# GpSimd makes the 16-bit high parts for four of eight pairs, VectorE copies two key projections

**Profile.** One profiled execution on the slowest core, in us unless ns is written; L12 is line 12 of the kernel. 1 busy time (PEld: TensorE's weight loads), 2 busy tenths in 40 slices (PEclk: granted clock), 3 DMA queues, 4 the chain that ended last, 5 costly groups with the idle time before them and its releaser, 6 DMA issues.

```text
span 1096.6 us, 33887 instructions
## 1 busy us (share of the span) xinstructions
PE 1048.1 (96%) x12889; PEld 842.7 (77%) x12889; DVE 928.6 (85%) x2185; ACT 1033.9 (94%) x1545; POOL 852.4 (78%) x784
## 2 busy tenths in 40 slices
PE   5789999999999999999999999999999999999987
PEld 4467787777787777787777788777787777787776
DVE  6988889888889888889888889888889888889872
ACT  4699999999999999999999999999999999999996
POOL 7677878887878887878887878887878887878763
PEclk9899999999999999999999999999999999999999
DMA  3344444344454334444334444434444334344341
GB/s 114 65 72 81 74 85 80 71 78 84 74 84 80 74 77 82 75 85 79 75 75 84 75 84 80 72 77 84 76 83 79 78 71 84 76 82 80 65 92 31
DMA packets 310487, 85.41 MB, mean 78 GB/s; under 512 B 282020, under 2 KB 309816, under 8 KB 310328
## 3 DMA queue, kind: packets, MB, share of 16 engines
q1 hardware_dynamic: 310328, 83.25, 39.8%
HBM read 11.09 MB, written 4.19 MB: 14 GB/s over the span
## 4 chain that ended last, share of the span: by engine, by line
PE 42%; ACT 38%; issue 11%; SPq 2%; DVE 2%; POOL 2%; DMA 2%; ACTq 0%; POOLq 0%
ACT clamped L597 11%; PE ps_scores L511 10%; ACT probs L604 9%; PE ps_aux L486 5%; PE ps_aux L431 4%; PE ps_y L559 4%; ACT L641 4%; ACT halves L612 4%; ACT L604 4%; PE ps_o L537 3%; PE ps_aux L433 3%; PE ps_aux L432 3%; ACT hid L641 3%; PE ps_o L539 2%; PE ps_o L538 2%
## 5 line engine op out<-in xcount | busy, mean ns | idle before, releaser
L973 POOL TENSOR_TENSOR probs_lo<-probs 128x1024 f16<-128x1024 f32 x256 | 485.1, 1895 | 208.1 <-ACT probs L604 208.1
L597 ACT ACTIVATE clamped<-ps_scores 128x1024 f32<-128x1024 f32 x256 | 265.9, 1039 | 24.9 <-PE ps_scores L511 20.9
L604 ACT ACTIVATE probs<-clamped 128x1024 f32<-128x1024 f32 x256 | 273.0, 1066 | 2.6
L763 DVE TENSOR_TENSOR halves<-ps_n,halves 128x512 f16<-128x512 f32 x256 | 174.9, 683 | 65.9 <-ACT halves L612 65.8
L537 PEld LDWEIGHTS ps_o<-v_hi,probs 128*128 128x128 bf16 x2048 | 183.9, 98 | 60.9 <-issue 58.4
L511 PE MATMUL ps_scores<-heads_T 64*128 64x256 f16 x3072 | 212.2, 271 | 11.8 <-ACT clamped L597 6.1
L537 PE MATMUL ps_o<-v_hi,probs 128*128 128x65 bf16 x2048 | 213.8, 195 | 5.5 <-POOL probs_lo L973 1.4
L538 PE MATMUL ps_o<-v_lo,probs 128*128 128x64 bf16 x2048 | 211.7, 193 | 0.0
L539 PE MATMUL ps_o<-v_hi,probs_lo 128*128 128x65 bf16 x2048 | 211.3, 194 | 0.0
L431 PE MATMUL ps_aux<-w_hi,xhT_hi 128*128 128x512 f32 x384 | 178.9, 466 | 19.3 <-ACT qk L628 6.8
L538 PEld LDWEIGHTS ps_o<-v_lo,probs 128*128 128x128 bf16 x2048 | 187.3, 98 | 0.0
(11 more groups left out here) (83 smaller groups left out, 1910.8 us busy)
## 6 DMA issues: line engine op xcount, KB each, us to landing
heads_T<-halves SPq DMA_TRANSPOSE x512, 2.5
x_in<-in_L_attn_tokens_dram SPq DMA_DIRECT2D x32, 128.0 KB, 2.4
x_res<-in_L_attn_tokens_dram SPq DMA_DIRECT2D x32, 128.0 KB, 2.3
out_dram<-y_sb SPq DMA_DIRECT2D x32, 128.0 KB, 2.0
sel_raw<-xn SPq DMA_DIRECT2D x192, 4.0 KB
qk<-in_L_attn_Wkv_dram SPq DMA_DIRECT2D x2, 512.0 KB, 5.6
qk<-in_L_attn_Wq_dram SPq DMA_DIRECT2D x1, 512.0 KB, 3.6
qk<-in_L_ffn_W_dram SPq DMA_DIRECT2D x2, 256.0 KB
```

The costliest lines, as they stand in the source:

```text
L597: nc.scalar.activation(clamped[:].rearrange("p j n -> p (j n)"), ps_scores[:].rearrange("p j n -> p (j n)"), ACT.Tanh).then_inc(clamp_done, 1)
L604: nc.scalar.activation(probs[:, pair % RING].rearrange("p j n -> p (j n)"), clamped[:].rearrange("p j n -> p (j n)"), ACT.Exp, bias=LIFT, ...
L973: g.tensor_tensor(probs_lo[:, buf].rearrange("p j n -> p (j n)"), probs[:, buf].rearrange("p j n -> p (j n)"), probs[:, buf].rearrange("p ...
```

**Starting point.**

- time, median of 3 runs: 1099.09 us (1098.5 to 1099.18)
- the profiled execution: 1098.77 us, span 1096.6 us
- TensorE (PE) busy: 1048.1 us, 96%
- ScalarE (ACT) busy: 1033.9 us, 94%
- VectorE (DVE) busy: 928.6 us, 85%
- GpSimd (POOL) busy: 852.4 us, 78%
- chain that ended last: PE 42%, ACT 38%, issue 11%, DVE 2%, POOL 2%

**Task.**

```python
q, k, v = split heads of (rmsnorm(xn) @ Wq, @ Wkv)
q, k = q / |q| * (gamma_q + 1) * 8,  k / |k| * (gamma_k + 1) * 8   # per head
sim  = tanh(q @ k.T / 50) * 50 * 64 ** -0.5
out  = softmax(sim) @ v            # then @ Wo
...
h = gelu(xn @ W1.T + scale * lowrank1(xn) + b1);  ffn = h @ W2.T + scale * lowrank2(xn) + b2
```

**Patch.** For pairs 0, 1, 6 and 7 the high part is made by GpSimd, in the new task `hi`: it doesn't read ps_n but multiplies the queries and keys in SBUF by the reciprocal norms itself, writing 16 bits. For that VectorE copies the norms from PSUM to SBUF (`root_copy`) once per batch. VectorE still normalises all pairs into ps_n and subtracts. ScalarE keeps the high parts of pairs 2 to 5. The first two of four key projections of a batch are copied from PSUM by VectorE and no longer by ScalarE.

```diff
--- before.py
+++ after.py
@@ -74,10 +74,10 @@
     [("half", 3), ("q", 3, 1), ("tanh",), ("exp",), ("k", 2, 1), ("k", 3, 1)],
     [("half", 3), ("tanh",), ("oT", 0, -1), ("exp",), ("xT", 0, 2)],
     [("half", 3), ("tanh",), ("oT", 1, -1), ("exp",), ("oT", 2, -1)],
-    [("half", 3), ("tanh",), ("oT", 3, -1), ("exp",), ("half", 4), ("hid", 0, 0), ("hid", 1, 0)],
+    [("tanh",), ("oT", 3, -1), ("exp",), ("hid", 0, 0), ("hid", 1, 0)],
     [("tanh",), ("q", 0, 2), ("exp",)],
-    [("half", 3), ("tanh",), ("q", 1, 2), ("exp",), ("v", 0, 1), ("v", 1, 1)],
-    [("half", 3), ("tanh",), ("exp",), ("k", 0, 2), ("k", 1, 2), ("v", 2, 1)],
+    [("tanh",), ("q", 1, 2), ("exp",), ("v", 0, 1), ("v", 1, 1)],
+    [("tanh",), ("exp",), ("v", 2, 1)],
     [("half", 3), ("tanh",), ("v", 3, 1), ("exp",), ("q", 2, 2)],
 ]
 VECTOR_STEPS = [
@@ -86,23 +86,25 @@
     [("halves", 3), ("divide",), ("normalise",), ("sum", 7, 1), ("low", 1, 0)],
     [("halves", 3), ("divide",), ("seed", 0), ("seed", 1), ("normalise",), ("newton", 0), ("newton", 1), ("newton", 2), ("newton", 3), ("newton", 4),
      ("halves", 4)],
-    [("divide",), ("newton", 5), ("newton", 6), ("newton", 7), ("newton", 8), ("normalise",), ("norm_stats",),
+    [("divide",), ("newton", 5), ("newton", 6), ("newton", 7), ("newton", 8), ("root_copy",), ("normalise",), ("norm_stats",),
      ("q", 0, 2)],
     [("halves", 3), ("divide",), ("normalise",), ("q", 1, 2), ("sum", 0, 2), ("v", 0, 1)],
-    [("halves", 3), ("v", 1, 1), ("divide",), ("normalise",), ("sum", 1, 2), ("v", 2, 1)],
+    [("halves", 3), ("v", 1, 1), ("divide",), ("k", 0, 2), ("normalise",), ("k", 1, 2), ("sum", 1, 2), ("v", 2, 1)],
     [("halves", 3), ("divide",), ("normalise",), ("v", 3, 1), ("sum", 2, 2), ("sum", 3, 2)],
 ]
 POOL_STEPS = [
-    [("lo",)],
+    [("hi", 6, 0), ("lo",)],
     [("square", 2, 1), ("square", 3, 1), ("lo",)],
-    [("bias",), ("lo",)],
+    [("bias",), ("hi", 7, 0), ("lo",)],
     [("select",), ("lo",)],
-    [("lo",)],
+    [("hi", 0, 1), ("hi", 1, 1), ("lo",)],
     [("rstd",), ("lo",)],
     [("norm_apply",), ("lo",)],
     [("square", 0, 2), ("square", 1, 2), ("lo",)],
 ]
 NORMALISE_LEAD = 4
+GPSIMD_PAIRS = (0, 1, 6, 7)
+SCALAR_PAIRS = (2, 3, 4, 5)
 SELECT_SLOT = 0
 STORE_SLOT = 2
@@ -212,6 +214,7 @@
         norm2 = sb("norm2", [P, TT * 2 * HEADS])
         newton_r = sb("newton_r", [P, TT * 2 * HEADS])
+        rnorm_sb = sb("rnorm_sb", [P, TT * 2 * HEADS])
         at = 4 * (DH + 1)
         rnorm, minus_half_norm2, newton_a = [ps_o[:, at + i * TT * 2 * HEADS:at + (i + 1) * TT * 2 * HEADS] for i in range(3)]
@@ -286,6 +289,8 @@
         v_hi_made = sem("v_hi_made")
         v_split = sem("v_split")
         half_hi_made = sem("half_hi_made")
+        half_hi_pool = sem("half_hi_pool")
+        rnorm_copied = sem("rnorm_copied")
         half_lo_made = sem("half_lo_made")
         heads_turned = [sem(f"heads_turned{c}") for c in range(4)]
         oT_copied = sem("oT_copied")
@@ -344,6 +349,13 @@
             ahead, pair = (slot + lead) // PAIRS, (slot + lead) % PAIRS
             return (ahead, pair) if STAGE[ahead] in st.stages else None
+
+        def wait_half_hi(eng, b, pair):
+
+            if pair in GPSIMD_PAIRS:
+                eng.wait_ge(half_hi_pool, len(GPSIMD_PAIRS) * b + GPSIMD_PAIRS.index(pair) + 1)
+            else:
+                eng.wait_ge(half_hi_made, len(SCALAR_PAIRS) * b + SCALAR_PAIRS.index(pair) + 1)
         def run_all(eng, run):
             for n in range(-2, batches + 2):
@@ -391,8 +403,11 @@
                 b, _, _ = st.batch(ahead)
                 wait(sp, scores_done, 2 * PAIRS * (b - 1) + 2 * pair + 2)
-                for half, made in enumerate((half_hi_made, half_lo_made)):
-                    sp.wait_ge(made, PAIRS * b + pair + 1)
+                for half in range(2):
+                    if half == 0:
+                        wait_half_hi(sp, b, pair)
+                    else:
+                        sp.wait_ge(half_lo_made, PAIRS * b + pair + 1)
                     sp.dma_start(heads_T[:, half, pair].rearrange("p t j n -> p (t j) n"),
                                  halves16[:, pair % 4, half].rearrange("p a n -> p (a n)"),
                                  transpose=True).then_inc(heads_turned[pair % 4], 16)
@@ -622,8 +637,9 @@
                     wait(act, norm2_made, 8 * (b - 1) + 4 * (k // 2) + k % 2 + 1)
                     nc.scalar.activation(sq_q[:, k], bank, ACT.Square).then_inc(q_squared, 1)
                 elif kind == "k":
-                    if k == 0:
-                        wait(act, qk_normed, PAIRS * (b - 1))
+                    wait(act, qk_normed, PAIRS * (b - 1))
+                    wait(act, half_hi_pool, len(GPSIMD_PAIRS) * (b - 1))
+                    wait(act, k_copied, 4 * b + k)
                     t, c = k // 2, 2 + k % 2
                     nc.scalar.copy(qk[:, par, t, c * 512:(c + 1) * 512], bank).then_inc(k_copied, 1)
                 elif kind == "v":
@@ -743,6 +759,13 @@
                     v.scalar_tensor_tensor(rnorm if k == 8 else newton_r[:], newton_a, 1.5, newton_r[:],
                                            ALU.add, ALU.mult).then_inc(newton_step, 1)
+            def root_copy(st):
+
+                b, _, _ = st.batch(1)
+                dve.wait_ge(newton_step, 9 * b + 9)
+                wait(dve, half_hi_pool, len(GPSIMD_PAIRS) * b)
+                v.tensor_copy(rnorm_sb[:], rnorm).then_inc(rnorm_copied, 1)
+
             def normalise(st, ahead, pair):
                 b, par, _ = st.batch(ahead)
@@ -759,7 +782,8 @@
             def halves(st, ahead, pair):
                 b, _, _ = st.batch(ahead)
-                dve.wait_ge(half_hi_made, PAIRS * b + pair + 1)
+                wait_half_hi(dve, b, pair)
+                dve.wait_ge(qk_normed, PAIRS * b + pair + 1)
                 v.tensor_tensor(halves16[:, pair % 4, 1].rearrange("p a n -> p (a n)"), ps_n[:],
                                 halves16[:, pair % 4, 0].rearrange("p a n -> p (a n)"), ALU.subtract)\
                     .then_inc(half_lo_made, 1)
@@ -795,9 +819,17 @@
                     dve.wait_ge(q_squared, 4 * b + k + 1)
                     if k == 0:
                         wait(dve, qk_normed, PAIRS * (b - 1))
+                        wait(dve, half_hi_pool, len(GPSIMD_PAIRS) * (b - 1))
                     t, c = k // 2, k % 2
                     v.tensor_tensor(qk[:, par, t, c * 512:(c + 1) * 512], bank, g_bc[:, c * 512:(c + 1) * 512],
                                     ALU.mult).then_inc(q_scaled, 1)
+                elif kind == "k":
+                    dve.wait_ge(aux_filled["k"], 4 * b + k + 1)
+                    if k == 0:
+                        wait(dve, qk_normed, PAIRS * (b - 1))
+                        wait(dve, k_copied, 4 * b)
+                    t, c = k // 2, 2 + k % 2
+                    v.tensor_copy(qk[:, par, t, c * 512:(c + 1) * 512], bank).then_inc(k_copied, 1)
                 elif kind == "v":
                     dve.wait_ge(v_hi_made, 4 * b + k + 1)
                     t, c = k // 2, k % 2
@@ -861,6 +893,9 @@
                         elif what == "newton":
                             if "front" in st.stages:
                                 newton(st, *k)
+                        elif what == "root_copy":
+                            if "front" in st.stages:
+                                root_copy(st)
                         elif what == "norm_stats":
                             if "load" in st.stages:
                                 norm_stats(st, 3)
@@ -966,6 +1001,19 @@
                 wait(pool, norm2_made, 8 * b + 4 * t + c - 3)
                 g.tensor_tensor(sq_k[:, k % 2], part, part, ALU.mult).then_inc(k_squared, 1)
+            def hi_part(st, pair, ahead):
+
+                b, par, _ = st.batch(ahead)
+                if pair == 0:
+                    pool.wait_ge(q_scaled, 4 * b + 4)
+                    pool.wait_ge(k_copied, 4 * b + 4)
+                pool.wait_ge(rnorm_copied, b + 1)
+                wait(pool, heads_turned[pair % 4], 32 * ((PAIRS * b + pair) // 4))
+                r = rnorm_sb[:].rearrange("p (a h) -> p a h", h=HEADS)[:, :, 2 * pair:2 * pair + 2]
+                g.tensor_tensor(halves16[:, pair % 4, 0].rearrange("p a (h d) -> p a h d", d=DH),
+                                pair_of_qk(par, pair).rearrange("p a (h d) -> p a h d", d=DH),
+                                r.unsqueeze(3).to_broadcast([P, 2 * TT, 2, DH]), ALU.mult).then_inc(half_hi_pool, 1)
+
             def lo_part(st, pair):
                 b, _, _ = st.batch(0)
                 buf = pair % RING
@@ -989,6 +1037,9 @@
                         if what == "lo":
                             if "attn" in st.stages:
                                 lo_part(st, s)
+                        elif what == "hi":
+                            if STAGE[k[1]] in st.stages:
+                                hi_part(st, *k)
```

**Outcome.** New time over old: 0.9718, so faster.

The changed kernel took 1067.9 us (median of 4 runs, 1066.35 to 1068.79) where the kernel before took 1098.8 in the same comparison: ratio 0.9718, 95% interval 0.9701 to 0.9735, about 31 us faster. The table shows the two profiled executions, and what one step of the pipeline (one batch) costs: the distance from one gelu table load of ScalarE to the next, which is the same to a few hundredths in most steps.

A forecast was written before the change was run, and what follows sets the result against it. ScalarE was taken to pace the step's second part; once relieved, four close engines would keep a step above 30 us. A step of 31.4 us, 0.9 less, times 32 batches saves 29 us: 1070 us, range 1048 to 1098.

The forecast's parts named there:

- ScalarE sets the pace after slot 3, and loses 3.6 us per batch: From 512 to 529.5 us ScalarE paces the step; losing four casts and two copies saves it 3.6 us per step.
- The two copies taken from ScalarE are part of the relief: Two copies of 0.58 us each leave ScalarE for VectorE, counted within the 3.6 us per step of relief.
- TensorE's own work comes to 29 to 30 us per step: Three TensorE slots of about 3.6 us in the first part and similar ones after come to 29 to 30 us.
- GpSimd grows by 4.2 us and VectorE by 1.4 us per batch: Four products take GpSimd from 25.74 to about 29.9 us per step; copies take VectorE from 28.08 to about 29.5.
- Two of the products cost nothing, since GpSimd idled there: Two of four GpSimd products fall in its 3.43 us wait for the exp behind the gelu, so should cost nothing.
- The 3.43 us of waiting: GpSimd's idle time before the change, waiting for the exp behind the gelu, where two products were to fit.
- A step comes to 31.4 us, 0.9 less: With four engines close and GpSimd still awaiting some exps, a step of 32.3 us falls to 31.4 us.
- The 32.3 us: The length the prediction took for one pipeline step before the change.
- The rival, GpSimd or VectorE handing over late: GpSimd hands over probs_lo late, or VectorE delays halves and banks: about 1115 us; chance of slower 0.17.
- the half microsecond that would have turned the sign: The rival's assumed cost per step, for each late handover, beyond what ScalarE gives back, giving about 1115 us.

**Why the prediction held, and which of its terms did not.**

The main cause first. The kernel became 31 us faster (1098.8 to 1067.9 us) because ScalarE no longer makes four casts of 0.60 us per batch, two ahead of the gelu and two behind it. There ScalarE had run late and TensorE had stood for a bank that ScalarE had to empty. With GpSimd still making those four high parts, but ScalarE given four casts of the same size that nobody needs, the kernel took 1092.9 us: 25 of the 31 us were lost, though VectorE waited for ScalarE's casts no longer than in the changed kernel (1.4 against 1.8 us over the run, 65.8 before). With the four products on GpSimd alone, and the two key copies back on ScalarE, it took 1067.2 us: the casts are the whole gain.

- **ScalarE sets the pace after slot 3, and loses 3.6 us per batch.** Right in direction. The exps show the gain: from the exp of pair 3 to that of pair 6 took 13.56 us before and 12.20 after (7.26 + 2.82 + 3.48 against 6.67 + 2.55 + 2.98), and TensorE's slots 5 and 6 became 1.29 us shorter. That ScalarE then stops setting the pace went too far: in most steps of the changed kernel about 10 us of the chain still run through it, from slot 3 over the gelu to slot 5, ahead of VectorE's queue (23% of the chain over the run, 38% before). The size of the relief was too large: ScalarE's busy time fell by 85.4 us, 2.7 us per batch. A cast that follows another instruction starts before that one ends (starts at 511.42 and 511.88, while the first lasts 0.59 us), so six instructions in a queue cost less than the sum of their lengths.
- **The two copies taken from ScalarE are part of the relief.** They brought nothing. Without them the time is the same, 1067.2 against 1067.9 us, and with them alone, all casts on ScalarE, the kernel took 1106.15 us, 0.7% more than before. Moved to VectorE, the copy waits behind VectorE's subtractions instead of ScalarE's exp, and slot 0 grows from 3.56 to 3.80 us.
- **TensorE's own work comes to 29 to 30 us per step.** This is the term that was mis-sized: it is 31.4 to 31.6 us. The estimate took 3.6 us for every slot from three slots in the first part; slots 3, 4 and 5 take 4.0 us and slot 6, with four projections, 5.0. With half of four sums left out on VectorE the kernel ran at 31.64 us per step with 74% of the chain on TensorE, and the shortest length of each slot in any run with TensorE's whole work adds up to about 31.4. So only 1.2 to 1.4 us per step (of 32.86) could be won by relieving the other engines, whatever ScalarE gave back. The busy share hid this: TensorE read 98.4% busy before and 99.9% after. The Trainium skill, in "Perfetto Trace Analysis", section "Identifying the Most-Contended Engine", warns that the busy share of matmuls is not a good measure of how close a kernel is to TensorE's roofline; the trace agrees that this share says little, as the slots are 1.29 us shorter at a share only 1.4 points higher.
- **GpSimd grows by 4.2 us and VectorE by 1.4 us per batch.** Measured 4.0 (129.0 us over 32 batches) and 1.2 (38.9 us). The Trainium skill's "GPSIMD Engine Reference", section "Engine selection", puts two-input elementwise work on GpSimd at about twice VectorE's time; here the product of 128x512 took 1051 ns on GpSimd and 687 on VectorE (which reads the norms from PSUM and writes there), 1.5 times, and the measurement decides.
- **Two of the products cost nothing, since GpSimd idled there.** True only as far as that idle time lasts. The 3.43 us of waiting were used up, down to 0.21 ahead of the same instruction and 0.55 ahead of the two products: with one more product of 0.74 us the kernel took 1085.8 us, 0.64 us more per step. In the kernel without the key copies on VectorE the chain of waits runs through just these two products, on to the squares of the keys and, by way of VectorE, to TensorE.
- **A step comes to 31.4 us, 0.9 less.** The steps are 32.86 and 31.82 us, so the saving was 1.04. The level was wrong by half a microsecond on both sides. The 32.3 us are the length of a window, 500.9 to 533.2 us, that fell short of a step: the scores of the same slot begin at 500.98 and 533.86. Nor do they follow from the span: 1096.6 us over 32 batches is 34.3, start and end included. The 0.9 us themselves follow from no sum: the terms, 3.6 us of relief and a floor of 29 to 30 us, would have allowed more than 2, and a cautious round figure was put in their place. That 1070 us came out near 1067.9 is partly luck, as the relief was too large and the floor too low.
- **The rival, GpSimd or VectorE handing over late.** It was there in small: slot 0 grew by 0.26 us. In the changed kernel VectorE reached the scaling of the queries late there; with the two copies back on ScalarE the slot was as long (3.83 us), and the chain came through GpSimd. The growth took back a fifth of what slots 5 and 6 gained. It didn't reach the half microsecond that would have turned the sign.

What ends the gain is not one engine. Taking 1.1 us per batch from VectorE gave 5.6 us, 0.93 us taken from TensorE on top of it 4.5 us more, and the step went 31.82, 31.64, 31.47. At 31.82 the chain ran through ScalarE and then VectorE, at 31.64 through TensorE, and at 31.47 in most steps through ScalarE and VectorE again, in seven longer ones through GpSimd. All four lie within a few tenths of a microsecond of each other. Whether moving more of ScalarE's work alone would still pay wasn't tried; with TensorE's list at 31.4 to 31.6 us it could bring 0.2 to 0.4 us per step at most, by this estimate.

**What to carry to other kernels.**

Before counting what a relieved engine gives back, sum the other engines' own lists slot by slot, each slot from a step in which they don't wait there; the smallest distance to the present step is the most that can be won, here 1.2 to 1.4 of the 2.7 us by which ScalarE was relieved. Look at the chain of several steps, and at the length of each, before naming the engine that holds them: in one of the kernels here a step of 31.85 us ran through GpSimd, and most of the others, of 31.47 us, through ScalarE. An engine's idle time is not slack if the idle stands ahead of a queue that is full to its end: GpSimd was idle 1.4 us per step and could take 0.1. A change in two parts should be timed in its parts: here one was the whole gain and the other, alone, a loss.

**What the runs showed of the hardware.**

GpSimd at 95% busy in place of 80% did not slow VectorE: the product into PSUM took 687 ns before and after, the sums of queries 677 and 676, the subtraction 683 and 681, and GpSimd's own low parts 1895 and 1895. The Trainium skill, in "SBUF — State Buffer", section "Who interferes with whom", says that a VectorE instruction with at most one SBUF input, outside the two-port modes, doesn't contend with GpSimd; each of these three reads one operand from SBUF, the second, if any, from PSUM, and the rows agree.

On ScalarE the same cast cost differently by its neighbours: between an exp and the table load of the gelu, neither of which it overlaps, taking it out brought the next exp 0.59 us nearer, its full length; in a queue of copies the next instruction starts some 0.46 us after it.
